# Six of 39 embedding tables looked up by TensorE matmuls instead of gathers

**Profile.** The page is one execution under the profiler, slowest core; times in us unless marked ns, Lnnn a source line. Parts: engine busy times, 40 slices in busy tenths (PEclk is TensorE's granted clock), DMA queues, the critical chain, the costliest instruction groups (busy, mean ns, idle before and its releaser), DMA issues.

```text
span 1571.8 us, 13706 instructions
## 1 busy us (share of the span) xinstructions
PE 858.3 (55%) x4685; PEld 522.3 (33%) x4685; DVE 666.5 (42%) x1051; ACT 564.0 (36%) x1515; POOL 605.9 (39%) x628
## 2 busy tenths in 40 slices
PE   1025454654819166482846529373481855639697
PEld 1011221332515043251523215142250533325356
DVE  2008363443717046171633427153360643527481
ACT  0000242441707135170534406144170533507555
POOL 7740717254270714527072440716327063450000
PEclk7557677776969678696877759687695876859899
DMA  7503645271634417162442715436162451815230
GB/s 180 153 16 101 166 110 159 63 179 33 179 91 118 124 56 208 34 189 61 132 128 73 193 24 144 109 114 152 30 188 57 122 143 51 213 35 154 73 117 1
DMA packets 174788, 175.80 MB, mean 112 GB/s; under 512 B 145598, under 2 KB 156302, under 8 KB 157118
## 3 DMA queue, kind: packets, MB, share of 16 engines
q1 hardware_dynamic: 154750, 164.66, 37.1%
q0 software_dynamic: 19968, 10.26, 4.9%
HBM read 159.63 MB, written 15.21 MB: 111 GB/s over the span
## 4 chain that ended last, share of the span: by engine, by line
PE 30%; issue 23%; another core or an unknown queue 22%; DVE 16%; ACT 7%; DMA 2%; SPq 1%; DVEq 0%; ACTq 0%
PE hidden L355 13%; DVE blocks L620 12%; PE gram L376 8%; PE fin L393 5%; ACT arena L524 3%; DVE gst L636 2%; ACT xdiag L512 1%; PE fin L398 1%; DMA xt<-emb 1%; PE misc L433 1%; DVE gst L596 1%; PE fin L417 1%; ACT hid_high L495 1%; DMA arena<-in_fold 1%
## 5 line engine op out<-in xcount | busy, mean ns | idle before, releaser
L331 POOL DMA_INDIRECT emb<-in_tbl,ids_tile x624 | 605.7, 971 | 797.3 <-issue 795.0
L620 DVE TENSOR_TENSOR blocks<-x_copy 117x512 f32<-117x512 f32 x780 | 485.4, 687 | 732.3 <-remote 341.8
L355 PE MATMUL hidden<-blocks,w_pairs 117*64 117x512 f32 x1792 | 476.8, 655 | 240.7 <-issue 137.4
L524 ACT ACTIVATE arena<-gram 64x480 f32<-64x480 f32 (+2 forms) x938 | 294.6, 314 | 798.6 <-remote 395.0
L355 PEld LDWEIGHTS hidden<-blocks,w_pairs 117*64 117x64 f32 x1792 | 166.9, 148 | 477.1 <-issue 337.1
L376 PE MATMUL gram<-xdiag,gst 128*103 128x156 f32 x1000 | 188.9, 347 | 223.9 <-DVE gst L636 157.4
L376 PEld LDWEIGHTS gram<-xdiag,gst 128*103 128x103 f32 x1000 | 160.9, 198 | 309.8 <-DVE gst L636 187.3
L393 PE MATMUL fin<-arena,w_fin 128*128 128x128 f32 x640 | 94.4, 296 | 81.4 <-issue 81.1
L512 ACT ACTIVATE xdiag<-gst 32x468 f32<-32x468 f32 (+1 forms) x256 | 119.4, 466 | 3.8
L393 PEld LDWEIGHTS fin<-arena,w_fin 128*128 128x128 f32 x640 | 88.8, 213 | 79.6 <-issue 79.6
L495 ACT ACTIVATE hid_high<-hidden 32x512 f32<-32x512 f32 x128 | 75.3, 589 | 1.9
(11 more groups left out here) (49 smaller groups left out, 290.5 us busy)
## 6 DMA issues: line engine op xcount, KB each, us to landing
x_copy<-xt SPq DMA_DIRECT2D x434, 312.0 KB
emb<-in_tbl,ids_tile POOLq DMA_INDIRECT x624
xt<-emb SPq DMA_DIRECT2D x64, 152.0 KB
xt<-emb SPq DMA_DIRECT2D x32, 104.0 KB
arena<-in_fold SPq DMA_DIRECT2D x1, 2688.0 KB
xt<-emb SPq DMA_DIRECT2D x32, 56.0 KB
x_copy<-xt SPq DMA_DIRECT2D x4, 256.0 KB
x_copy<-xt SPq DMA_DIRECT2D x14, 56.0 KB
```

The lines of the kernel that those rows point to most:

```text
L331: pool.indirect_dma_start(out=emb[u][:, f * D:(f + 1) * D], out_offset=None, in_=tables[f], in_offset=bass.IndirectOffsetOnAxis(ap=ids_til ...
L355: mm = nc.tensor.matmul(hidden[64 * c:64 * c + 64, k % 2, bank, :], w_pairs[0:ROWS, t, bank * HALF_HID:bank * HALF_HID + HID], blocks[0:RO ...
L524: op = nc.scalar.activation(out[:, :, cols].rearrange("p h (u b) -> p h u b", u=2), g[rows, i], ACT.Copy)
L620: op = nc.vector.tensor_tensor(blocks[0:ROWS, at + c, :], a[:, cols], b[:, cols], ALU.mult)
```

**Old kernel.**

| what | value |
|---|---|
| median of three runs | 1567.56 us |
| the profiled execution, its span | 1573.6 us, 1571.8 us |
| TensorE matmuls | busy 858.3 us (55%), 4685 of them |
| VectorE | busy 666.5 us (42%) |
| ScalarE | busy 564.0 us (36%) |
| GpSimd | busy 605.9 us (39%), 624 gathers |
| mean granted TensorE clock | 0.753 of full |
| DMA | 175.80 MB, mean 112 GB/s |
| first product `blocks` (chain that ended last) | starts at 136.44 us |
| chain that ended last | PE 30%, issue 23%, another core or an unknown queue 22%, DVE 16% |

**Computes.**

```python
e = jnp.stack([tbl_0[ids[:, 0]], ..., tbl_38[ids[:, 38]]], axis=1)   # 2048 x 39 x 32
conv1 = einsum('bid,bjd,ijk->bkd', e, e, W1.reshape(39, 39, 128))
hidden1, final1 = conv1[:, :64, :], conv1[:, 64:, :]
conv2 = einsum('bid,bjd,ijk->bkd', e, hidden1, W2.reshape(39, 64, 128))
z = sum(concatenate([final1, conv2], axis=1), axis=2)                # 2048 x 192
h = relu(concatenate([z, dense_ctx], axis=1) @ W_top1 + b_top1)
h = relu(h @ W_top2 + b_top2)
y = h @ W_top3
```

**Patch.** Six tables of 1,000 rows (26, 28, 29, 34, 35, 36) are no longer gathered, except in the first tile. For tiles 1 to 15 the prologue casts their indices to 16 bit, spreads them over 125 partitions by DMA, compares them on VectorE with eight row numbers each into 0/1 matrices in bfloat16, and multiplies these with the tables, whose float32 values are split into three bfloat16 parts: 720 matmuls of 96 columns in all, 120 a table. ScalarE and VectorE add the three parts into `looked_up`, and ScalarE copies each tile's share into `emb` two tiles ahead (`place`). Index loads stand ahead of the folding constants, which are now issued by ScalarE, and the folding matmuls come after three of the lookups. Each gram matmul is split in two, on 64 rows and 78 columns each. VectorE turns `hidden` before its next product and not after it. The last tile is spilled and loaded like the others. Output and dense columns are ordered by matmuls with permutation matrices.

```diff
-GM = Q * F
+GM = 2 * F
...
+HOT = [26, 28, 29, 34, 35, 36]
+N_HOT = len(HOT)
+HOT_ROWS = 1000
+HOT_P = 125
+HOT_C = HOT_ROWS // HOT_P
+HOT_TILES = TILES - 1
+HOT_IDS = HOT_TILES * P
+BANK_TILES = 5
+HOT_BANKS = HOT_TILES // BANK_TILES
+
+HOT_PLACE = [0, 1, 0, 1, 2, 1][:N_HOT]
+
+HOT_DONE = [N_HOT - HOT_PLACE[::-1].index(u) for u in range(2)]
...
+        part = N_HOT * HOT_C * D
+        words = turned[:, :, :, :].rearrange("p u r f -> p (u r f)")
+        hot_table = words[0:HOT_P, 0:3 * part].rearrange("p (s n) -> p s n", s=3)
+        upper = words[0:HOT_P, 0:3 * part].bitcast(BF16).rearrange("p (s n c d h) -> p s n c d h", s=3, n=N_HOT, c=HOT_C, h=2)
+        upper = upper[:, :, :, :, :, 1]
+        some = blocks[:, :, :].rearrange("p a b -> p (a b)").bitcast(I16)
+        rest = words[:, 3 * part:].bitcast(I16)
+        hot_index = [(some if n < 4 else rest)[0:HOT_P, n % 4 * HOT_IDS:(n % 4 + 1) * HOT_IDS] for n in range(N_HOT)]
+        ones_places = [copies[0:HOT_P, 0:4, :].rearrange("p a b -> p (a b)"),
+                       copies[0:HOT_P, 4:8, :].rearrange("p a b -> p (a b)"), arena[0:HOT_P, :]]
+        hot_ones = [ones_places[n].bitcast(BF16)[:, 0:HOT_C * HOT_IDS].rearrange("p (c n) -> p c n", c=HOT_C)
+                    for n in HOT_PLACE]
+        hot_in = act2[0:N_HOT * TILES, 0, :].bitcast(I32)
+        hot_narrow = act2[0:N_HOT * TILES, 1, :].bitcast(I16)[:, 0:P]
+        hot_sum = act1[:, :, :].rearrange("p a b -> p (a b)")[:, 0:HOT_TILES * D].rearrange(
+            "p (b t d) -> p b t d", b=HOT_BANKS, d=D)
...
+        def hot_banks(n):
+
+            place = hidden[:, :, :, :].rearrange("p u b c -> p (u b) c") if n % 2 else sums
+            return place[:, 0:HOT_BANKS, 0:BANK_TILES * 3 * D].rearrange("p b (t s d) -> p b t s d", s=3, d=D)
...
+        def gathers(tile, s):
+
+            part = PARTS[s]
+            each = len([f for f in range(part.start, part.stop) if f not in HOT])
+            return each * (tile // 2 + 1) + (part.stop - part.start - each if tile % 2 == 0 else 0)
...
+            sp.dma_start(hot_in, hot_ids.rearrange("n (t p) -> (n t) p", p=P)).then_inc(hot_in_loaded, 16)
+            sp.wait_ge(zeroed, 1)
+            sp.wait_ge(hot_cast, 1)
+            sp.dma_start(hot_t.rearrange("n (t p) -> (n t) p", p=P), hot_narrow).then_inc(hot_stored, 16)
+            sp.wait_ge(hot_stored, 16)
+            for n in range(N_HOT):
+                sp.dma_start(hot_index[n], hot_t[n, P:].partition_broadcast(HOT_P)).then_inc(hot_index_loaded[n], 16)
+                if n == 0:
+                    w1_hid = W1[0:(W1T - 1) * P, 0:HID].rearrange("(t p) k -> p t k", p=P)
+                    sp.dma_start(w1_in[:, 0:W1T - 1, :], w1_hid).then_inc(w1_loaded, 16)
+                    sp.dma_start(w1_in[0:W1LAST, W1T - 1, :], W1[(W1T - 1) * P:F * F, 0:HID]).then_inc(w1_loaded, 16)
             sp.dma_start(ids_tile[1][:, :], ids_t[1]).then_inc(ids_loaded[1], 16)
-            sp.wait_ge(zeroed, 1)
-            w1_hid = W1[0:(W1T - 1) * P, 0:HID].rearrange("(t p) k -> p t k", p=P)
-            sp.dma_start(w1_in[:, 0:W1T - 1, :], w1_hid).then_inc(w1_loaded, 16)
-            sp.dma_start(w1_in[0:W1LAST, W1T - 1, :], W1[(W1T - 1) * P:F * F, 0:HID]).then_inc(w1_loaded, 16)
-            sp.dma_start(fold, fold_c).then_inc(fold_loaded, 16)
-            sp.dma_start(identf[:, :], identf_c).then_inc(consts_loaded, 16)
-            sp.dma_start(dense_in[:, :, :], dense.rearrange("(t p) c -> p t c", p=P)).then_inc(consts_loaded, 16)
...
-            def last_tile(p):
-                copies_read(p, 1)
-                spill(p, 1, 0)
-                spill(p, 1, 1)
...
-                spill(p, 1, 2)
...
+                    if tile and s == 1:
+                        sp.wait_ge(placed, tile)
...
+            def look_up(u, first=False):
                 for f in range(F):
+                    if f in HOT and not first:
+                        continue
                     s = [part.start <= f < part.stop for part in PARTS].index(True)
...
-                for bank in range(2):
-                    for r in range(GROUPS[j]):
-                        place = 2 * sum(GROUPS[:j]) + bank * GROUPS[j] + r
-                        mm = nc.tensor.matmul(into[0:GS, bank, r * GM:(r + 1) * GM],
-                                              gst[k // 2][:, 2 * place + k % 2, 0:GS],
-                                              xdiag[:, place, :], start=True, stop=True)
+                for r in range(2 * GROUPS[j]):
+                    place = 2 * sum(GROUPS[:j]) + r
+                    for half in range(2):
+                        rows = slice(64 * half, 64 * half + 64)
+                        mm = nc.tensor.matmul(into[0:GS, half, r * GM:(r + 1) * GM],
+                                              gst[k // 2][rows, 2 * place + k % 2, 0:GS],
+                                              xdiag[rows, place, :], start=True, stop=True)
                 mm.then_inc(gram_filled, 1)
...
+            def look_up(n):
+                if n == 1:
+                    pe.wait_ge(dense_ready, 1)
+                if n >= 2:
+                    pe.wait_ge(hot_ready, n - 1)
+                if n == 0:
+                    pe.wait_ge(hot_split, 2)
+                pe.wait_ge(ones_ready, HOT_C * (n + 1))
+                banks = hot_banks(n)
+                for t in range(HOT_TILES):
+                    for c in range(HOT_C):
+                        mm = nc.tensor.matmul(banks[:, t // BANK_TILES, t % BANK_TILES], hot_ones[n][:, c, t * P:(t + 1) * P],
+                                              upper[:, :, n, c, :], start=(c == 0), stop=(c == HOT_C - 1))
+                mm.then_inc(hot_summed, 1)
+
+            pe.wait_ge(consts_loaded, 48)
             for t in range(TILES):
-                mm = nc.tensor.transpose(hidden[0:DENSE, t // 8, t // 4 % 2, (t % 4) * P:(t % 4 + 1) * P],
-                                         dense_in[:, t, :], identf[:, :])
+                mm = nc.tensor.matmul(hidden[0:DENSE, t // 8, t // 4 % 2, (t % 4) * P:(t % 4 + 1) * P],
+                                      dense_in[:, t, :], to_columns[:, :], start=True, stop=True)
             mm.then_inc(dense_turned, 1)
-            pe.wait_ge(dense_ready, 1)
+            for n in range(N_HOT):
+                if n == 3:
+                    fold_weights()
+                look_up(n)
+            pe.wait_ge(hot_ready, N_HOT)
...
+            def place(tile):
+                rows = emb[tile % 2][:, :].rearrange("p (f d) -> p f d", d=D)
+                for n in range(N_HOT):
+                    if n and HOT[n] == HOT[n - 1] + 1:
+                        continue
+                    end = next(m for m in range(n + 1, N_HOT + 1) if m == N_HOT or HOT[m] != HOT[n] + m - n)
+                    op = nc.scalar.activation(rows[:, HOT[n]:HOT[n] + end - n, :], looked_up[:, tile - 1, n:end, :], ACT.Copy)
+                op.then_inc(placed, 1)
+
             def spread_x(k, tile, chunk, part):
                 places = slice(0, SPREAD) if part == 0 else slice(SPREAD, HALF)
                 if part == 0 and k % 2 == 0:
                     act.wait_ge(xt_ready, tile + 1)
+                    if tile + 2 < TILES:
+                        act.wait_ge(spilled[tile % 2], 16 * SPILLS * (tile // 2 + 1))
+                        place(tile + 2)
...
-                        xdiag[rows, places, q * F:(q + 1) * F],
+                        xdiag[rows, places, q % 2 * F:(q % 2 + 1) * F],
                         gst[k // 2][rows, 2 * places.start + k % 2:2 * places.stop:2, HID:GS], ACT.Copy)
...
+            act.dma_start(row_number[:, :], hot_rows).then_inc(hot_loaded, 16)
+            for n, f in enumerate(HOT):
+                act.dma_start(hot_table[:, 0, n * HOT_C * D:(n + 1) * HOT_C * D],
+                              tables[f].rearrange("(p c) d -> p (c d)", c=HOT_C)).then_inc(hot_loaded, 16)
+            act.dma_start(to_columns[:, :], to_columns_c).then_inc(consts_loaded, 16)
+            act.dma_start(to_samples[:, :], to_samples_c).then_inc(consts_loaded, 16)
+            act.dma_start(dense_in, dense.rearrange("(t p) c -> p t c", p=P)).then_inc(consts_loaded, 16)
+            act.wait_ge(hot_index_loaded[1], 16)
+            act.dma_start(fold, fold_c).then_inc(fold_loaded, 16)
+            act.wait_ge(dense_turned, 1)
+            for c in range(4):
+                op = nc.scalar.activation(
+                    dense_rows[32 * c:32 * c + DENSE, :, :].rearrange("p (a b) n -> p a b n", a=2),
+                    hidden[0:DENSE, :, :, c * P:(c + 1) * P], ACT.Copy)
+            op.then_inc(dense_ready, 1)
+            for n in range(N_HOT):
+                act.wait_ge(hot_summed, n + 1)
+                if n:
+                    act.wait_ge(hot_ready, n)
+                nc.scalar.activation(hot_sum, hot_banks(n)[:, :, :, 2, :], ACT.Copy).then_inc(hot_copied, 1)
+            act.wait_ge(hot_ready, N_HOT)
+            place(1)
...
```

(152 more changed lines are left out.)

39 lines of the change are left out of this document (12 added, 27 removed).

**After the run.** Faster: a run takes 7.6% less time than it did.

The kernel after takes 1445.37 us (median of 10 runs, 1440.5 to 1448.92) against 1574.87 us for the kernel before on the same chip (10 runs, 1552.07 to 1605.34). Single executions, of the kernel before above all, come out some per cent slower with no change of the code, so ratios leave these out: here 0.924, 95% interval 0.920 to 0.928, or about 120 us. Its profiled execution has a span of 1444.5 us (before: 1571.8).

The account below looks back on a forecast made before the run. The prediction took the kernel to be bound by its gathers, whose windows starve the other engines; 1568 - 104 (windows) - 49 (grams and earlier turning) + 43 (prologue and last tile) = 1458 us, range 1385 to 1530.

Parts of the forecast that it names:

- The window's size: Each tile's run of gathers: six fewer shorten it by 6 x 1.24 = 7.4 us, 104 us over 14 tiles.
- The starving as the reason: While GpSimd gathers, 48.4 us a tile, the other engines, TensorE first, are taken to be starved of instructions.
- grams in halves: Gram matmuls in two overlapping row halves of 78 columns: may give a third back, counted as 2 us a tile.
- strongest way to a slower kernel: 1,000 more gram matmuls and 720 lookups lengthen windows and prologue beyond the gathers' gain: about 1600 us; slower given 0.08.
- Turning sooner: Earlier turning of hidden lets gram work run into the gather window: 1.5 us a tile gained.
- The prologue: Before the first product: lookups, comparisons and adds take 60 us against some 25 of folding and clearing, plus 35 us.
- The last tile: At the end of the kernel: the last tile's split spill is gone, plus 8 us.

**Why the prediction was right.**

**The time.** 1458 us was forecast, 1385 to 1530, and 1445.4 measured. The main cause is the one it named: GpSimd's gathers run back to back, TensorE hardly issues while they run, and fewer gathers shorten that stretch. Shown by putting the six gathers back into the changed kernel, into a tile that nobody reads: 1565.0 us, ratio 0.999 to the kernel before, so the gain of 119.6 us (1565.0 - 1445.4) goes with 90 gathers. Taking twelve gathers a tile out of the old kernel gave 193 us, ratio 0.878, with nothing else of the change made.

**The window's size.** The forecast took 6 x 1.24 us from each of 14 tiles, 104 us. From the changed kernel's side it is 119.6 us over 15 tiles, 1.33 us a gather; from the old kernel's side, twelve fewer gave 1.15 us a gather, six fewer 1.04 to 1.15 (87 to 97 us, runs far apart). The term was of the right size. In the trace the tiles of the steady part come 84.3 us apart and not 93.3.

**The starving as the reason.** It was read from folding matmuls of 0.21 us that stood 2.6 us apart "for want of nothing that the profile shows". The changed kernel has the same crawl in its grams: a weight load or a matmul every 1.4 us while GpSimd gathers, 92 matmuls in 15 us from four microseconds after the last gather, the DMA engines 5 to 10% busy at the end of the window. Gathers of 64 rows instead of 128 gained nothing (ratio 1.014): the number of gather instructions counts, not what they move. That the crawl is a want of instructions is the reading that fits; which part of the machine holds them back is not shown.

Two parts of the forecast's picture are too simple. It called the whole window starved, TensorE first; but between 520 and 530 us of the old kernel the DMA engines were 84 to 86% busy with the loads of copies, so that only what follows is a stall with little moving (8 to 13%). And there VectorE waited first: it made no product from 511 to 537.57 us, in a wait that the trace places on no engine of the core, and TensorE waited 22.84 us for that product. The forecast did not need either; it needed that a shorter run of gathers shortens the tile by as much, and that held.

The Trainium skill, Runtime: NRT & Kernel Launch, Instruction fetch mechanics, says that each engine's sequencer fetches its own instructions by DMA in blocks of 16 KiB, mostly hidden. The block size, by the Trainium skill 256 instructions, agrees with the profiles: the instruction queue rises from 37 packets (0.61 MB) to 51 (0.84 MB) as matmuls rise from 4685 to 6446, each with a weight load, which is about 64 bytes an instruction and 16 KiB a packet. "Mostly hidden" does not hold beside gathers, if fetching is what is slow there, which no run here shows.

**The step that failed: grams in halves.** The forecast counted a gain of 2 us a tile, 28 us, for matmuls of 64 rows and 78 columns that overlap. Split grams alone made the old kernel slower, ratio 1.029, and with six gathers fewer and the turning sooner they cost 22.8 us (1451.4 against 1428.6 us). The overlap is real: late in a dense stretch 24 halves take 1.32 us and 12 whole ones 1.84. But they are 1,000 matmuls more, in a kernel in which TensorE crawls for 20 to 30 us of each tile. With six gathers fewer and whole grams, `hidden` goes on 48.2 us after the window's start, with halves 50.4; TensorE's idle time with no wait that the profile shows, before grams, final sums and `hidden`, rises from 292 to 345 us, while its busy time falls by 23. In the old kernel with the halves alone the idle time is put down to VectorE instead (214.7 us before the grams, 2.6 to issue), and how the halves cost 2.9% there is not shown. The prediction had this mechanism, but as its strongest way to a slower kernel and not as a term of the sum: direction right, size far smaller than the 1600 us it named. The Trainium skill, TensorEngine Tiling (Array Packing), Theoretical Speedup, gives up to twice the speed for a dimension of 64 or less, and its Instruction Overhead warns against tiling a dimension that is small already. The trace shows 1.84 / 1.32 = 1.4 times where TensorE runs free, and a loss in the whole.

**Turning sooner.** Forecast 1.5 us a tile, 21 us. Alone it gave a ratio of 0.991, 14 us. With six gathers fewer it took the time to 1428.6 us, 38 us under the lowest of runs between 1466 and 1502 on another chip, which suggests but does not show that it is worth more beside the shorter window. The grams had waited 157 us for VectorE's transposes, which stood behind a product that the crawl delayed; alone, most of that wait moved to the final sums.

**The prologue.** Forecast 35 us more for the lookups; the first product starts at 147.3 us instead of 136.4, 11 us more. Against a kernel that has the rest of the change but no lookups and the old split spill, the spill of tile 3 starts 10 us later (311.3 and 301.2 us): that is what the lookups cost, not 35. The forecast set 60 us of lookups behind the last gather against 25 us of folding and clearing; it was 51.7 against 35.6, and the gathers before it ended 5 us sooner (95.7 and 100.7 us), for which the forecast took nothing off. A table's comparisons took 5.1 us and its 120 matmuls 5.4, but comparisons and matmuls of neighbouring tables run side by side, and the first table was looked up within the window.

**The last tile.** The old kernel wrote its rows to HBM in two steps and loaded copies of the first part in between. Without this split spill 8 us more were forecast. From the start of the last tile's spill to the final store it takes 117.4 us instead of 137.9. In the old kernel the last part's spill came 30 us after the first and stood on the chain that ended last for 19.3 us. The forecast had the sign wrong: in the eight kernels with the split spill this stretch takes 136.1 to 143.6 us, in the two without it 117.4 and 118.5, and one of the eight (136.1 us) has the halved grams and the sooner turning as well. So spilling the last tile like the others saved about 19 us.

**Balance.** A kernel with six gathers fewer, the sooner turning and the halved grams, but with no lookups and with the old split spill, has the ratio 0.923; the changed kernel has 0.924. So prologue, placing and last tile together cost nothing that can be measured: 10 us more at the start, about 19 less at the end. Without halves, six gathers fewer and the sooner turning gave about 138 us of the 125 forecast. That the sum came within 13 us is in part luck, for two errors of about 50 us cancelled: grams forecast as a gain of 28 us cost 23, while prologue and last tile, forecast at 43 us, cost about nothing.

**What to carry to other kernels.**

When one engine issues long runs of gathers, compare the rate of the other engines inside and outside those runs before trusting busy shares: GpSimd was 39% busy and still set the time, because the others could not work beside it. Then the number of gather instructions is what to save; halving the rows of each gained nothing here. And in such a kernel an instruction of TensorE has a price of its own: a split that makes the arithmetic 1.4 times faster but doubles the matmuls cost 1.6% where the trace shows the loss as issue, and 2.9% in the old kernel, where its way is not shown.

**What the runs showed that was not expected.**

- Replacing gathers by matmuls was nearly free: 720 lookup matmuls and 48 comparisons moved the first product by 11 us, and 90 gathers fewer gave 120 us.
- Spilling the last tile in one piece, expected to cost 8 us, saved about 19.
- A gather of 64 rows takes GpSimd 0.90 us, one of 128 rows 0.94: almost all of it is the instruction and not its rows.
- While gathers ran, TensorE issued one instruction about every 1.4 us. VectorE's instructions kept their length (two products 1.29 us in the window of the kernel after, four 2.50 outside), but it did only two such pairs from 600 to 620 us, after waits of 8.0 and 9.2 us. And the crawl went on for some 10 us after the last gather of the first window.
- The halved grams lost time, but they also halve `xdiag`, from 9,984 to 4,992 bytes a partition, in a kernel whose new `looked_up` takes 11,520. Whether the lookups can be had with whole grams was not tried on the chip; the kernel without them and with whole grams took 1.6% less than the one with halves.
